# Filler matmuls around the experts: contexts and combined keys in the last attention turn, first-half rows first, expert numbers one expert ahead

**Profile.** One profiled execution on the slowest core, in us unless ns is written; L12 is line 12 of the kernel. 1 busy time (PEld: TensorE's weight loads), 2 busy tenths in 40 slices (PEclk: granted clock), 3 DMA queues, 4 the chain that ended last, 5 costly groups with the idle time before them and its releaser, 6 DMA issues.

```text
span 487.1 us, 9530 instructions
## 1 busy us (share of the span) xinstructions
PE 412.6 (85%) x2597; PEld 338.1 (69%) x2597; DVE 366.7 (75%) x1499; ACT 336.8 (69%) x638; POOL 315.1 (65%) x241
## 2 busy tenths in 40 slices
PE   3999899489999449798688999888999889998876
PEld 2787678168998438787366767766777777677765
DVE  3799987113333238887899999999999999999981
ACT  3466352244445035665679999999999999999995
POOL 5126666505555500000389999999999999999993
PEclk9999995769999855755979999999999999999998
DMA  6996112116776160000000000000000000000000
GB/s 196 342 267 199 50 45 89 45 44 197 200 201 184 43 173 1 12 1 2 11 11 12 11 22 22 22 11 11 22 22 22 11 16 16 22 22 16 17 8 16
DMA packets 46515, 32.02 MB, mean 66 GB/s; under 512 B 4155, under 2 KB 42651, under 8 KB 46491
## 3 DMA queue, kind: packets, MB, share of 16 engines
q1 hardware_dynamic: 42635, 25.01, 18.5%
q0 software_dynamic: 2624, 6.43, 3.7%
q10 hardware_dynamic: 1232, 0.31, 0.3%
HBM read 19.02 MB, written 10.62 MB: 61 GB/s over the span
## 4 chain that ended last, share of the span: by engine, by line
POOL 36%; PE 24%; issue 14%; DVE 14%; ACT 8%; DMA 3%; POOLq 1%; ACTq 0%; DVEq 0%; SPq 0%
POOL arena_sb L497 20%; POOL arena_sb L489 12%; PE banks L985 6%; PE banks L995 6%; DVE picked_sb L1547 5%; POOL slot_rows L446 3%; ACT sc_sb L694 3%; DVE xh_sb L1472 1%; ACT arena_sb L763 1%; PE banks L1040 1%; PE banks L892 1%; ACT xn_sb L533 1%; DMA bv_sb<-bv 1%; PE banks L1049 1%; PE banks L978 1%
## 5 line engine op out<-in xcount | busy, mean ns | idle before, releaser
L497 POOL TENSOR_TENSOR arena_sb<-arena_sb,picked_sb 128x1096 f32<-128x1096 f32 (+1 forms) x46 | 151.8, 3329 | 10.1 <-DVE picked_sb L1547 10.1
L489 POOL TENSOR_TENSOR arena_sb<-near_sb,sim_y_sb 128x1024 f32<-128x1024 f32 (+1 forms) x32 | 74.1, 2338 | 69.7 <-DVE near_sb L1512 69.7
L1547 DVE SCALAR_TENSOR_TENSOR picked_sb<-arena_sb,best_sb,banks 128x548 f32<-128x548 f32 x128 | 90.3, 777 | 0.2 <-POOL arena_sb L489 0.2
L763 ACT ACTIVATE arena_sb<-arena_sb,bsum_sb 128x548 f32<-128x548 f32 x124 | 83.0, 742 | 8.3 <-DVE bsum_sb L1555 7.4
L1129 PEld LDWEIGHTS banks<-ident_sb,arena_sb 128*128 128x128 f32 x496 | 57.8, 153 | 24.7 <-issue 16.2
L1129 PE MATMUL banks<-ident_sb,arena_sb 128*128 128x128 f32 x496 | 61.8, 279 | 5.0 <-DVE arena_sb L1560 5.0
L755 ACT ACTIVATE arena_sb<-arena_sb 128x2192 f32<-128x2192 f32 x32 | 65.6, 2051 | 0.2
L483 POOL DMA_INDIRECT token_rows<-arena_sb,token_of_sb x32 | 30.7, 960 | 37.0 <-DVE arena_sb L1399 28.6
L1094 PEld LDWEIGHTS banks<-xt_sb,w_up_t_sb 128*128 128x128 f32 x256 | 32.8, 200 | 19.5 <-ACT w_t_sb L529 17.5
L1119 PE MATMUL banks<-w_down_t_sb,h_sb 128*128 128x128 f32 x256 | 35.8, 285 | 8.9 <-DVE x_all_sb L1566 8.9
L1094 PE MATMUL banks<-xt_sb,w_up_t_sb 128*128 128x128 f32 x256 | 36.9, 290 | 6.6 <-ACT w_t_sb L529 5.9
(11 more groups left out here) (180 smaller groups left out, 838.0 us busy)
## 6 DMA issues: line engine op xcount, KB each, us to landing
w_sb<-w SPq DMA_DIRECT2D x32, 256.0 KB, 3.5
slot_rows<-arena_sb POOLq DMA_DIRECT2D x4, 528.0 KB, 6.1
arena_sb<-slot_rows SPq DMA_DIRECT2D x16, 132.0 KB, 2.2
x_all_sb<-x SPq DMA_DIRECT2D x8, 256.0 KB, 3.3
token_rows<-x_all_sb SPq DMA_DIRECT2D x8, 256.0 KB, 2.7
x_all_sb<-token_rows SPq DMA_DIRECT2D x8, 256.0 KB, 4.8
xt_sb<-x_t_sb SPq DMA_DIRECT2D x32, 64.0 KB, 1.9
out<-x_all_sb SPq DMA_DIRECT2D x32, 64.0 KB, 1.5
```

Of the source, the lines that this page charges most:

```text
L489: pool.tensor_tensor(vv[p][:, 0:n, 0:DENSE].rearrange("p h (i j) -> p h i j", i=XI), near[p][:, 0:n, TOP:2 * TOP].unsqueeze(3).broadcast_t ...
L497: pool.tensor_tensor(pp[p][:, heads, :], pp[p][:, heads, :], picked[p][:, heads, :], ALU.mult).then_inc(weighed, 1)
L763: ins = act.activation(pp[p][:, h, :], pp[p][:, h, :], ACT.Silu, scale=bsum[p][:, h:h + 1])
L1547: ins = dve.scalar_tensor_tensor(out=picked[p][:, h, :], in0=vv[p][:, h, 0:WIDE], scalar=best[p][:, h, TOP - 1:TOP], in1=scores_of(p), op0 ...
```

**Timings so far.**

- median of 3 runs: 486.14 us (486.07 to 488.97)
- the profiled execution's own time: 488.88 us
- its span, first to last instruction: 487.1 us
- mean granted clock of TensorE: 0.905 of full
- busy share of the span: PE 85%, DVE 75%, ACT 69%, POOL 65%
- DMA: 32.0 MB, mean 66 GB/s

**Task.**

```
x = x + cross_attention_1(layernorm(x), ctx)      # 16 heads, strided keys, projections
x = x + experts_top1(layernorm(x))                # 16 experts, 256 slots each
x = x + causal_cross_attention(layernorm(x), ctx) # scores = layernorm(x) . ctx
x = x + mlp_and_product_keys(layernorm(x))        # 512 small experts found by two sets of 64 keys

# experts_top1: every token goes to its best expert, in the order of the tokens
gate = softmax(x @ Wg); idx = argmax(gate)
loc = rank of the token among those of its expert; tokens with loc >= 256 are dropped
out = relu(x @ w1[idx]) @ w2[idx] * gate
```

**Patch.** It has four parts.

- **Fillers in the last turn.** The combined keys move from the end of PE's list to between `attention(3, 0)` and `probabilities_t(3, 1)`, into banks 2 and 3 instead of 1 and 5. The first piece of the contexts goes between `attended_t(3, 0)` and `attention(3, 1)`, the second between `logits(3, 0)` and `attended_t(3, 1)`. ACT copies them out at two places of its own turn. The other three pieces wait until the first half's last scatters have landed.
- **Extra matmuls.** Behind the fifth piece PE does three matmuls of 512 columns whose result nobody reads, and three more after the experts, once the results of the even-numbered experts have landed (`WARM = 3`).
- **The first half's rows first.** DVE makes the shifts of the last turn itself (`shifts2`, one instruction instead of POOL's two), and does the first half's `locations`, `rows` and `gates` before the second half's statistics.
- **Expert numbers one expert ahead.** POOL copies the token numbers of expert e + 1 before it scatters the results of expert e, and waits for `tokens_kept` once.

```diff
+CONTEXT_BANKS = (1, 4)
+WARM = 3
...
             for p in two:
-                shifts2(NI - 1, TT_HALVES[p])
                 scatters(NI - 1, p, TT_HALVES[p])
 
 
-            for e in range(NE):
+            def numbers(e):
                 b, nth = e % NBUF, e // NBUF
                 if nth:
                     pool.wait_ge(y_out[b % 2], 32 * (2 * nth - 1 + b // 2))
                 pool.wait_ge(xe_in[b], 32 + 16 * nth)
                 pool.tensor_copy(token_of[b][:, :], xe[b][:, :, AT_TOKEN].bitcast(U32)).then_inc(token_of_ready, 1)
-                pool.wait_ge(tokens_kept, 16 * NB)
-                pool.wait_ge(y_ready, 1 + e + 1)
-                hold(pool, token_of_ready, 1 + e + 1)
+
+            numbers(0)
+            pool.wait_ge(tokens_kept, 16 * NB)
+            for e in range(NE):
+                if e + 1 < NE:
+                    numbers(e + 1)
+                pool.wait_ge(token_of_ready, 1 + e + 1)
+                hold(pool, y_ready, 1 + e + 1)
                 for n in two:
                     pool.indirect_dma_start(out=tokens, out_offset=bass.IndirectOffsetOnAxis(
-                        ap=token_of[b][:, n:n + 1], axis=0), in_=ye[b % 2][:, n, :], in_offset=None).then_inc(y_out[b % 2], 16)
+                        ap=token_of[e % NBUF][:, n:n + 1], axis=0), in_=ye[e % 2][:, n, :], in_offset=None
+                    ).then_inc(y_out[e % 2], 16)
...
+            def contexts_out(n):
+                lo, hi = pieces[n]
+                act.wait_ge(cc_mm, n + 1)
+                copy(cc_ready, ctx_row[:, lo:hi], bank[CONTEXT_BANKS[n % 2]][:, 0:hi - lo])
+
...
                 else:
+                    contexts_out(0)
                     roots2(i, TT_HALVES[0])
...
             choice_exps(NI - 1, TT_HALVES[0])
+            contexts_out(1)
             roots2(NI - 1, TT_HALVES[1])
             choice_exps(NI - 1, TT_HALVES[1])
-            for n, (lo, hi) in enumerate(pieces):
-                act.wait_ge(cc_mm, n + 1)
-                copy(cc_ready, ctx_row[:, lo:hi], bank[(7, 2, 3, 4, 6)[n]][:, 0:hi - lo])
+            for n in range(2, len(pieces)):
+                contexts_out(n)
...
+            def combined_keys():
+                pe.wait_ge(wts_z, 32)
+                pe.wait_ge(shift_ready, NB)
+                for s in two:
+                    for h in range(HP):
+                        c, lo = s * 2 + h // 2, (h % 2) * NK
+
+                        ins = pe.matmul(bank[2 + h % 2][:, c * NK:(c + 1) * NK], wq1[lo:lo + NK, c, :],
+                                        keys1[lo:lo + NK, c, :], start=True, stop=True, skip_group_check=True)
+                        ins.then_inc(z_mm, 1)
+
+            def contexts(n):
+
+                lo, hi = pieces[n]
+                if n == 0:
+                    pe.wait_ge(u_ready, NB)
+                elif n == 1:
+                    pe.wait_ge(x1_ready, NB - 1)
+                else:
+                    pe.wait_ge(cc_ready, n - 1)
+                pe.matmul(bank[CONTEXT_BANKS[n % 2]][:, 0:hi - lo], centre[:, :], ctx_row[:, lo:hi],
+                          start=True, stop=True).then_inc(cc_mm, 1)
...
                 attention(i, 0)
                 if more:
                     keys_values(i + 1, 0)
+                else:
+                    combined_keys()
                 probabilities_t(i, 1)
                 attended_t(i, 0)
                 if more:
                     keys_values(i + 1, 1)
+                else:
+                    contexts(0)
                 attention(i, 1)
                 if more:
                     projected_keys(i + 1, 0)
                 logits(i, 0)
+                if not more:
+                    contexts(1)
                 attended_t(i, 1)
...
-            pe.wait_ge(wts_z, 32)
-            pe.wait_ge(x1_ready, NB)
-            pe.wait_ge(u_ready, NB)
-            for s in two:
-                for h in range(HP):
-                    c, lo = s * 2 + h // 2, (h % 2) * NK
-
-                    ins = pe.matmul(bank[1 + 4 * (h % 2)][:, c * NK:(c + 1) * NK], wq1[lo:lo + NK, c, :],
-                                    keys1[lo:lo + NK, c, :], start=True, stop=True, skip_group_check=True)
-                    ins.then_inc(z_mm, 1)
             places(NI - 1, TT_HALVES[1])
-            for n, (lo, hi) in enumerate(pieces):
-                pe.matmul(bank[(7, 2, 3, 4, 6)[n]][:, 0:hi - lo], centre[:, :], ctx_row[:, lo:hi],
-                          start=True, stop=True).then_inc(cc_mm, 1)
+            pe.wait_ge(scattered[(NI - 1) % 2][0], 16 * BT * (NI // 2))
+            contexts(2)
+            contexts(3)
+            contexts(4)
+            pe.wait_ge(cc_ready, 4)
+            for _ in range(WARM):
+                pe.matmul(bank[4][:, :], centre[:, :], ctx_row[:, 0:512], start=True, stop=True)
             pe.wait_ge(z_ready, 2)
...
+            pe.wait_ge(y_out[0], 32 * (NE // 2))
+            for _ in range(WARM):
+                pe.matmul(bank[1][:, :], centre[:, :], ctx_row[:, 0:512], start=True, stop=True)
...
+            def shifts2(i, of):
+                tiles = slice(i * TT + of.start, i * TT + of.stop)
+                dve.wait_ge(root2_ready, part(i, of))
+                dve.scalar_tensor_tensor(out=x_all[:, tiles, AT_SHIFT], in0=mv2[:, of, 0], scalar=-1.0, in1=x_all[:, tiles, AT_RSTD],
+                                         op0=ALU.mult, op1=ALU.mult).then_inc(rstd2_ready, 1)
...
                     choices(i, TT_HALVES[0])
                     choice_shift(i, TT_HALVES[0])
+                    shifts2(i, TT_HALVES[0])
+                    locations(i, TT_HALVES[0])
+                    rows(i, TT_HALVES[0])
+                    gates(i, TT_HALVES[0])
                 statistics2(i, 1)
...
-            gates(NI - 1, TT_HALVES[0])
-            locations(NI - 1, TT_HALVES[0])
-            rows(NI - 1, TT_HALVES[0])
             choices(NI - 1, TT_HALVES[1])
             choice_shift(NI - 1, TT_HALVES[1])
+            shifts2(NI - 1, TT_HALVES[1])
             locations(NI - 1, TT_HALVES[1])
```

More of the change, by code:

```diff
@@ L409, in shifts1, with shifts2 @@
                 pool.tensor_scalar(nb[:, :], nb[:, :], -1.0, None, ALU.mult).then_inc(rstd1_ready, 1)
-            def shifts2(i, half):
-                of = half or slice(0, TT)
-                tiles = slice(i * TT + of.start, i * TT + of.stop)
-                pool.wait_ge(root2_ready, part(i, half))
-                step(pool.tensor_tensor(ve2[:, of], mv2[:, of, 0], x_all[:, tiles, AT_RSTD], ALU.mult))
-                pool.tensor_scalar(x_all[:, tiles, AT_SHIFT], ve2[:, of], -1.0, None, ALU.mult).then_inc(rstd2_ready, 1)
+            def shifts2(i):
+                tiles = slice(i * TT, i * TT + TT)
+                pool.wait_ge(root2_ready, i + 1)
+                step(pool.tensor_tensor(ve2[:, :], mv2[:, :, 0], x_all[:, tiles, AT_RSTD], ALU.mult))
+                pool.tensor_scalar(x_all[:, tiles, AT_SHIFT], ve2[:, :], -1.0, None, ALU.mult).then_inc(rstd2_ready, 1)
             def counts(i):
@@ L459, in _ @@
                 counts(i)
-                shifts2(i, None)
+                shifts2(i)
                 rows(i)
@@ L1379, in _ @@
                 put = z1[:, :].rearrange("p (c r k) -> p c r k", c=HP, r=2)[:, :, r]
-                made = bank[1 + 4 * r][:, 0:HP * NK].rearrange("p (c k) -> p c k", c=HP)
+                made = bank[2 + r][:, 0:HP * NK].rearrange("p (c k) -> p c k", c=HP)
                 dve.tensor_copy(put[:, 0:2, 0:NK - XI], made[:, 0:2, XI:NK])
```

**Forecast.** The prediction took TensorE at 1.2 GHz in some stretches and POOL's scatter list as the bounds. Terms 2.5 + 2.0 + 0.8 + 1.0 = 6.3 us gave 479.8 against the median; with 0.4 allowed, 480.2 us, range 476.9 to 483.7.

**Effect.** The edit saved 1.0% of the run time.

The change takes 481.85 us (median of 10 runs, 478.25 to 484.31) against 486.69 us (median of 10 runs too, and not of three as ahead of the prediction; 485.77 to 488.97): 0.990 of the time before, with a 95% interval from 0.987 to 0.993, 4.8 us less. Timed once more (e8) it took 481.51 against 486.17, 0.992 (0.990 to 0.995). The profiled execution took 479.52 us by its own time, 9.4 us less than the one profiled before (488.88). So only about half of what the two profiles show is in the medians.

What follows compares the result with a forecast made beforehand.

Steps and rivals of the forecast that it cites:

- Part 1: Last routing turn to POOL's last scatter: fillers, row order and shifts bring it 2.5 us earlier, between 1.9 and 3.1.
- the full case: Last routing turn: the clock stays high, both halves are ready in time for POOL, and the gain is 3.1 us.
- 1.2 us on the clock: Last routing turn: gain 3.1 us if the clock stays high, 1.9 if it falls at about 78 us.
- Part 2: Start of the experts: extra PE work gives a warm clock, 2.0 us of 2.4; lower bound -1.3.
- Part 3: Last expert's scatters: no longer waiting for POOL's copy of the numbers, they start 0.8 us earlier.
- Part 4: Start of the second attention: extra matmuls give first transposes and scores the high clock, 1.0 us, ends -0.3 and 1.5.
- its 2.7 us above the median: Whole kernel: profiled execution 488.88 us against median 486.14; 0.4 left for low-clock time the change would remove only once.
- the full gain: Rival for all four parts: clock high all along, 7.8 us gained, 478.3 us; chance 0.18.
- The clock that is not held at the experts: Rival: extra matmuls end too early or do not lift the clock; 3.0 us left, 483.1 us; chance 0.17.
- Fillers in the way: Rival in the last turn: with a low clock ahead of the keys, fillers delay the scatters; 488.5 us; chance 0.06.
- Only the POOL edits work: Rival: DVE's wait eats the row order; 0.8 us and 0.8 for POOL's shifts left, some 484.5; chance 0.04.
- Scatters beside a busy DVE: Rival: more two-input DVE work beside POOL's scatters blocks them, costing 8 us and ending at 488; chance 0.03.

Runs made afterwards that it cites:

- e8: The change itself timed and traced once more, with no edit; 481.51 us against 486.17 for the kernel before, 0.992.
- e2: The change with the combined keys and first two context pieces moved back behind the last turn; 483.55 us, 0.992 of before.
- e3: The change with the last turn's shifts back on POOL and the first half's gates, locations and rows behind the second half's statistics; 483.81 us, 0.994 of before.
- e1: The change without its six extra matmuls (three ahead of the experts, three ahead of the second attention); 484.26 us, 0.995 of before.
- e10: The change without the three extra matmuls ahead of the experts, keeping those ahead of the second attention; 483.06 us, 0.993 of before.
- e4: The change with token numbers copied as before, each behind the scatters of the expert before; 481.29 us, 0.988 of before.
- e5: The change with the extra matmuls ahead of the experts also waiting for the second half's scatters to land; 480.12 us, 0.989 of before.
- e6: The change plus one 512-column matmul (two in the first group) ahead of each group's wait for exponentials in the second attention; 477.95 us, 0.983 of before.
- e7: The change with the edits of e5 and e6 together; 477.22 us, 0.981 of before.
- e9: The change without the three extra matmuls ahead of the second attention, keeping those ahead of the experts; 483.32 us, 0.992 of before.
- e12: e7 with four extra matmuls instead of three ahead of the second attention; 477.34 us, 0.980 of before.
- e11: The kernel before, with nothing of the change, plus e6's fillers in the second attention alone; 484.00 us, 0.994 of before.

**Why the prediction was right.**

The forecast was 480.2 us in a range of 476.9 to 483.7; measured were 481.85 us, with 4.8 us of gain for 5.9 forecast, and the mechanisms came as described. The likeliest verdict, faster by more than 1% (0.66), did not quite come: 4.84 us are 0.99% of 486.69, with an interval from 0.7 to 1.3%, so the time lies on that line and not clearly beyond it. Step by step:

- **Part 1** was put at 2.5 us between 1.9 and 3.1. The last scatter moved from 94.00 to 90.58, and counted from turn 2's last one by 3.10: the full case, in which the clock did not fall at 78 (it stayed up to 83.7). In nine of the other ten traces with the new rows that count is 10.30 to 10.43, in e2 10.63. The row order and the shifts make 2.16 of it (e3). The fillers make 0.32 (e2). I had hung 1.2 us on the clock, but between two cases that both have the fillers in the way; no run has the fillers and a fall at 78, so that term as it stands is not measured. What was not asked is what the fillers are worth against none, and that is little.
- **Part 2** was put at 2.0 and is 2.33 (6.90 to 4.57), with the extra matmuls as its cause: nine of the ten traces that have them at the experts show 4.57 or 4.58 (e3 has 6.14), and e1 and e10, without them, 7.05 and 7.25. The gap behind the extra matmuls, put at 1.2 us or more, was 0.24.
- **Part 3** was put at 0.8 and is 0.77 (1.08 to 0.31; e4).
- **Part 4** was put at 1.0 and is 0.71 (5.14 to 4.43). It is not in every trace: of nine that have the three matmuls, two had 3.85 (e4, e10), two 4.4 (the change, e8) and five 5.17 or 5.18, no gain at all. What sets them apart stands in the traces. In the four with a gain the clock was low when the three matmuls began or fell at once; they took 4.2 to 4.5 us, the clock rose on the way, and PE was idle for 0.9 to 1.6 us ahead of the tokens. In the five without one (e2, e3, e5, e6, e7) the clock was still high, so they took 2.81 us and were done early, PE was idle for 2.5 to 2.7, and the clock fell in the last half microsecond ahead of the tokens. This is e7:

```profile
162.37 2.81 PE L1052 MATMUL banks<-ctx_t_sb,centre_sb 128*128 128x512 f32 x6 [3.26 <-DMA token_rows<-arena_sb,token_of_sb]
167.84 1.11 PE L1062 MATMUL banks<-ident_sb,x_all_sb 128*128 128x128 f32 x4 [2.65 <-DMA x_all_sb<-token_rows]
```

  The prediction allowed for matmuls that end too late, and not for ones that end too early. Why the clock was still high in five traces is not shown; PE had been idle for 3.3 us ahead of the three matmuls in all nine.
- **The sum** by these steps is 3.1 + 2.3 + 0.8 + 0.7 = 6.9 us for the 6.3 that I had. The profiles differ by another 2.4, in places where nothing was changed: 0.3 ahead of turn 2's last scatter (which starts between 79.89 and 80.89 in the traces), 0.6 from exponentials to sums, and 1.46 in the last pass, from the start of POOL's last sums to the end (20.81 to 19.35 us). Sixteen transposes there took 3.45 us at the low level before and 1.97 after:

```profile
477.66 3.45 PE L1129 MATMUL banks<-ident_sb,arena_sb 128*128 128x128 f32 x16 [2.32 <-DVE arena_sb L1560]
```

```profile
469.86 1.97 PE L1169 MATMUL banks<-ident_sb,arena_sb 128*128 128x128 f32 x16 [2.31 <-DVE arena_sb L1608]
```

  e1, e9 and e12 have about 21.0 us in the last pass again, the other nine traces some 19.3. The page showed it: slice 40 is at 8 in the earlier trace rows, which the prediction passed over since nothing behind 234 us is changed.
- **The step that was off** is the one from the profiled execution to the median. I took its 2.7 us above the median as an offset and left 0.4 for clock losses that the change would remove. But by all that the runs show they were clock losses for the most part. Its mean granted clock was 0.905. Of 56 other executions of the kernel before, the 13 with 0.905 to 0.909 have a median of 487.4 us, the 33 with 0.912 to 0.919 one of 486.4, and the 10 with 0.922 or more one of 485.0. e11, the kernel before up to the second attention, has the last scatter at 12.90 and the first round at 5.93 us, 0.5 and 1.0 less than in the profile from which I worked, and its last pass at 19.3. Against such an execution I estimate from these steps 2.6 + 1.4 + 0.8 + 0.7 = 5.5 us for the change, or 4.8 where part 4 gives nothing. That is near the measured size, but it rests on one trace, and which steps a median execution of either kernel has is not shown.
- **Luck** has a share in the nearness: the parts came 0.6 us larger than forecast, and the way from the profiles to the medians took 2.1 us off and not 0.4.

The rivals: the full gain (3.1, 2.4, 0.8, 1.5) came in the trace but for half of part 4, and did not come in the median. The clock that is not held at the experts is what some executions of the change may be (4 of 10 in e8 took over 484 us), not one of its two traces. Fillers in the way: the second half's attention did start later, at 75.56 for 75.08, but it ended earlier. "Only the POOL edits work" is out, since the first round got shorter. Scatters beside a busy DVE took 0.96 us (81.74 to 85.5), as before. The prediction's comparison of 0.95 and 1.04 shows less than it says, since the scatter at 83.90 also took 1.04 with DVE at work: both of these are the first behind a wait. And no row tells whether DVE was in a two-port mode, so the trace shows no blocking for these shapes and does not test the warning that the prediction quotes.

The 3.0 us that the prediction set against "under 1%" were its own forecast. Measured, parts 2 and 4 are 3.0 us (0.6%), but e6's fillers take off another 3.6 by the medians, so what the low level costs in this kernel is at least some 6.6 us, or 1.4%.

**What to carry to other kernels.**

Where an engine's clock depends on what it did just before, an otherwise useless matmul pays if it ends just ahead of the work that is waited for: at the second attention, extra matmuls that ended 0.9 to 1.6 us ahead gave 0.7 to 1.3 us, and those that ended 2.5 to 2.7 ahead gave nothing. How early they end depends on the level at which they start, so size them for both. To tie them to the event that comes last before that work (e5) is the natural remedy at the experts, but its gain is within the noise. Put one into each wait of a stage that has many (e6: 3.6 us for nine matmuls). Look at whose list the last event stands in: POOL's own two small instructions between its scatters and a late release cost 2.2 us (e3), and all the fillers in that stretch are worth 0.3 (e2). And when one profile lies off the median, ask which steps are at the low clock in it before taking the distance as constant.

**What was not expected.**

- The change's own times spread over 6 us (478.25 to 484.31), those of the kernel before over 3.2. With the second attention's clock held (e6, e7) it is 2.8 to 3.2 again, but over six runs each, and e9 has 2.2 over six without it, so the cause is not shown.
- The second attention runs with the clock now at one level and now at the other without any difference in the code: 57.28 and 59.05 us in two traces of the change. With fillers it is 54.44, 54.61 and 54.98 (e6, e7, e12).
- A PE stretch with more work in it can be shorter: e6 adds nine matmuls to a stage that ran at the low level for 38 of its 57 us, and the stage gets 2.8 us shorter.
